# A transformer layer pair for four batches: one batch after another, or three batches side by side

### Which function is being tuned?

```python
# x: (4, 512, 128); ctx: (4, 154, 128); 16 heads of 8; 8 experts, 2 for each token
x = x + cross_attention(layernorm(x), ctx, ctx, mask)          # first attention, no projections
h = bit_linear(layernorm(x), w1)                               # feed-forward: 8-bit inputs, ternary weights
h = silu(depthwise_conv1d(h, conv_w, conv_b))                  # three taps along the sequence, 512 channels
x = x + bit_linear(h, w2)
x = x + cross_attention(layernorm(x) @ Wq.T + bq, ctx @ Wk.T + bk, ctx @ Wv.T + bv) @ Wo.T + bo   # second
z = layernorm(x)
comb = softmax(top2(-hyperbolic_distance(project(z @ Wp + bp), project(centroids))))   # expert choice
x = x + sum_e comb[:, e] * (gelu(z @ W1[e] + b1[e]) @ W2[e] + b2[e])
```

### What was edited?

The unit of the streams becomes a period. Period p has the first attention of batch a = p+1, the feed-forward part and the second attention of b = p, and the expert choice of m = p-1; p runs from -1 to 3, and the end follows as before. The instructions of the three batches are interleaved by hand on each engine. An expert tile of batch m is worked on one period later than its choice, at new named points. PSUM banks are given out anew: the convolution alternates between two banks (it had four), the down product has one bank (it had four), and the chain of the choice has one. The copies of the attention outputs `o_t` go from VectorE to ScalarE. The context buffer is doubled; `x_hi` and `x_lo` lie in `rows`.

```diff
-CONV_BANKS = (4, 1, 2, 3)
-DOWN_BANKS = (0, 4, 1, 2)
+CONV_BANKS = (4, 5, 4, 5)
+DOWN_BANK = 4
+CHAIN_BANK, LAST_CHAIN_BANK = 7, 4
...
+EARLY = 8
+SLOT_WORK = [slot_steps(0, SLOT_TILES), slot_steps(0, EARLY) + slot_steps(EARLY, SLOT_TILES), slot_steps(0, SLOT_TILES)]
+SLOT_POINTS = {
+    0: [((2, f"max_{n}"), 4 if n < 9 else 2) for n in range(12)] + [((2, "shift"), 45)],
+    1: [((3, "conv_3"), 2), ((3, "hidden_1"), 4), ((3, "hidden_3"), 2), ((3, "down"), 4), ((3, "norm2"), 3),
+        ((3, "query"), 3), ((3, "key_features"), 6)]
+       + [((3, f"max_{n}"), 2) for n in range(10)] + [((3, "shift"), 45)],
+    2: [((4, "outputs"), 6), ((4, "attention"), 2), ((4, "norm3"), 11), ((4, "projected"), 45)],
+}
...
+        def early(m, k):
+            return m == 1 and k < EARLY
+        def slot_bank(m, k):
+            if early(m, k):
+                return bank(k % 2)
             return bank(5 if k % 2 else 7)
+        def slot_out_bank(m, k):
+            return bank(2 if early(m, k) else 6)
+        def chain_bank(m):
+            return bank(LAST_CHAIN_BANK if m == DENSE else CHAIN_BANK)
+        def norm3_bank(m):
+            return bank(3 if m == DENSE else CHAIN_BANK)
+        def z_bank(m, n=1, at=0):
+            return bank((2 if m == DENSE else 6) + at, n)
...
+        def at_period(p):
+            return tuple(n if 0 <= n < BATCH else None for n in (p + 1, p, p - 1))
...
+            first_keys(0)
+            for p in range(-1, BATCH):
+                a, b, m = at_period(p)
+                if m is not None:
+                    split_rows(m)
+                    square(m)
+                if b is not None:
+                    residual(b)
+                if m is not None:
+                    scatter(m)
+                if a is not None:
+                    if a + 1 < BATCH:
+                        first_keys(a + 1)
+                    second_keys(a)
+                if p >= 2:
+                    gather(p - 2)
...
+            def copy_outputs(b, l, g):
+                wait(act, pv[l], b, g + 1)
+                nc.scalar.activation(o_t[:, g], bank(4 + g % 2), ACT.Copy).then_inc(o_out[l].sem, 1)
...
+            def period(p):
+                a, b, m = at_period(p)
+                first, second, choice = (n is not None for n in (a, b, m))
+                if choice:
+                    normalise(m, 1)
+                if first:
+                    maxima(a, 0, range(2))
+                if choice:
+                    third_residual(m)
+                if first:
+                    maxima(a, 0, range(2, 6))
+                if second:
+                    quantised_hidden(b, 0)
+                if first:
+                    maxima(a, 0, range(6, 8))
+                if second:
+                    quantised_hidden(b, 1)
+                if first:
+                    maxima(a, 0, range(8, 12))
+                if second:
+                    second_residual(b)
+                if choice:
+                    projection(m)
+                if second:
+                    if choice and m != DENSE:
+                        wait(dve, split, m, 2)
+                    layernorm(b, 2, x2, xn)
+                if choice:
+                    route_distances(m)
+                if second:
+                    second_query(b)
+                if p == DENSE:
+                    slot_adds(0)
+                if choice:
+                    route_ranks(m)
+                    route_weights(m)
+                    sort_choices(m)
+                elif second:
+                    sort_constants()
                     low_expert_weights()
-                copy_outputs(1, 0)
-                if not last:
-                    first_norm(b + 1)
-                for g in range(1, GROUPS):
-                    copy_outputs(1, g)
-                normalise(1)
-                wait(dve, o_mm, b, 1)
-                wait(dve, x2b_out, b, 1)
-                nc.vector.tensor_tensor(x3[:], bank(0).rearrange("p (t d) -> p t d", t=TILES), x2_bo[:],
-                                        ALU.add).then_inc(x3_out.sem, 1)
-                wait(dve, x3_out, b, 1)
-                layernorm(b, 3, x3, xn)
-                if not experts:
-                    centroid_constants()
-                if not last:
-                    bias_keys_values(b + 1)
+                else:
+                    make_bitnet_weights()
+                    make_taps()
+                    project_centroids()
+                if first:
+                    normalise(a, 0)
+                    first_residual(a)
+                if second:
+                    maxima(b, 1, range(2))
+                    if choice:
+                        start_sum(m)
+                    else:
+                        transpose_centroids()
+                        bias_rows()
+                    maxima(b, 1, range(2, 12))
+                    if not choice:
+                        centroid_constants()
+                if first:
+                    bias_keys_values(a)
+                    quantised_input(a)
+                    if a + 1 < BATCH:
+                        first_norm(a + 1)
+                    low_input(a)
...
+            def period(p):
+                a, b, m = at_period(p)
+                first, second, choice = (n is not None for n in (a, b, m))
+                if second:
+                    convolution(b, 0)
+                if choice:
+                    if first:
+                        wait(pe, k_ready[0], a, 1 + PER_GROUP)
+                    else:
+                        wait(pe, kv_out, b, 1)
+                    attention_transposes(m)
+                if first:
+                    if p < 0:
+                        token_scores(a, 0, 0)
+                        token_scores(a, 0, 1)
+                        key_features(a, 0)
+                        pe.wait_ge(s_bit, 2)
+                        nc.tensor.matmul(bank(5)[:, 0:2], ones[:], abs_sums[:], start=True, stop=True).then_inc(s_wsum, 1)
+                    else:
+                        first_maxima(a, range(2))
+                if second:
+                    convolution(b, 1)
+                if choice:
+                    output_product(m)
+                if first:
+                    first_maxima(a, range(2, 4))
+                if second:
+                    convolution(b, 2)
+                if first:
+                    first_maxima(a, range(4, 6))
+                if second:
+                    convolution(b, 3)
+                slots_at(p, "conv_3")
+                if choice:
+                    norm_transposes(m)
+                if first:
+                    first_maxima(a, range(6, 8))
+                if second:
+                    hidden_transposes(b, 0)
+                    hidden_transposes(b, 1)
+                    slots_at(p, "hidden_1")
+                if first:
+                    first_maxima(a, range(8, 10))
+                if second:
+                    hidden_transposes(b, 2)
+                if first:
+                    first_maxima(a, range(10, 11))
+                if second:
+                    hidden_transposes(b, 3)
+                    slots_at(p, "hidden_3")
+                if first:
+                    first_maxima(a, range(11, 12))
+                    feature_transposes(a, 0, TILES - 1)
+                if second:
+                    down_products(b)
+                slots_at(p, "down")
+                if first:
+                    wait(pe, q_out[0], a, TILES)
+                    wait(pe, masks, a, 2)
+                    score_pair(a, 0, 0)
+                    score_pair(a, 0, 1)
+                if choice:
+                    projection(m, a)
+                if first:
+                    for k in range(2, 5):
+                        score_pair(a, 0, k)
+                    if second:
+                        wait(pe, x2_out, b, TILES)
+                    weighted_values(a, 0, 0)
+                    score_pair(a, 0, 5)
+                slots_at(p, "norm2")
+                if second:
+                    norm2_transposes(b)
+                slots_at(p, "query")
+                if first:
+                    score_pair(a, 0, 6)
+                    if p < 0:
+                        pe.wait_ge(s_bit, 3)
+                    weighted_values(a, 0, 1)
+                if second:
+                    second_query(b)
+                if first:
+                    for k in range(7, PAIRS):
+                        score_pair(a, 0, k)
+                    weighted_values(a, 0, 2)
+                if second:
+                    q_transposes(b, 1)
+                slots_at(p, "key_features")
+                if first:
+                    weighted_values(a, 0, 3)
+                if choice:
+                    rank_choices(m)
+                if first:
+                    outputs_by_token(a, 0)
+                if second:
+                    if choice:
+                        if not first:
```

(184 more changed lines are left out.)

826 lines of the change are left out of this document (375 added, 451 removed).

### What did one profiled run look like?

One profiled execution on the slowest core, in us unless ns is written; L12 is line 12 of the kernel. 1 busy time (PEld: TensorE's weight loads), 2 busy tenths in 40 slices (PEclk: granted clock), 3 DMA queues, 4 the chain that ended last, 5 costly groups with the idle time before them and its releaser, 6 DMA issues.

```text
span 579.1 us, 9785 instructions
## 1 busy us (share of the span) xinstructions
PE 461.0 (80%) x3471; PEld 266.0 (46%) x3471; DVE 353.1 (61%) x1136; ACT 263.4 (45%) x448; POOL 101.1 (17%) x111
## 2 busy tenths in 40 slices
PE   1787475778892988798876898797889897999897
PEld 1222132135322386264225486183245774477786
DVE  7796666756858358258766458358675664248212
ACT  1356132533350364654643465662633646544242
POOL 4300004003005004004016313004034200005000
PEclk9999595596997799799998999799989998999899
DMA  6680100000003200000005100000003101011000
GB/s 182 212 242 1 53 1 0 1 1 1 0 1 93 64 1 21 19 2 19 1 8 171 29 20 20 18 3 18 1 22 111 25 19 37 1 33 38 19 1 19
DMA packets 31973, 22.14 MB, mean 38 GB/s; under 512 B 5672, under 2 KB 28472, under 8 KB 31928
## 3 DMA queue, kind: packets, MB, share of 16 engines
q1 hardware_dynamic: 29528, 17.90, 10.6%
q0 software_dynamic: 1536, 3.15, 1.8%
q10 hardware_dynamic: 864, 0.47, 0.3%
HBM read 13.98 MB, written 7.54 MB: 37 GB/s over the span
## 4 chain that ended last, share of the span: by engine, by line
PE 61%; DVE 25%; ACT 10%; issue 3%; DMA 1%; DVEq 0%; ACTq 0%
PE ps L1676 10%; DVE q_feat L1293 8%; PE ps L1518 5%; PE ps L1607 5%; ACT probs L784 5%; PE ps L1792 5%; PE ps L1710 3%; PE ps L1658 2%; PE ps L1661 2%; PE ps L1796 2%; PE ps L1757 2%; PE ps L1717 2%; PE ps L1655 2%; PE ps L1594 2%; PE ps L1595 2%
## 5 line engine op out<-in xcount | busy, mean ns | idle before, releaser
L1293 DVE TENSOR_REDUCE q_feat<-ps 128x6 f16<-128x924 f32 (+1 forms) x96 | 93.0, 1015 | 16.0 <-PE ps L1710 10.4
L784 ACT ACTIVATE probs<-ps 128x1024 f32<-128x1024 f32 x80 | 78.0, 1026 | 37.0 <-PE ps L1655 16.7
L1299 DVE COPY o_t<-ps 128x512 f32<-128x512 f32 x32 | 22.1, 691 | 62.9 <-PE ps L1676 62.7
L1607 PE MATMUL ps<-ew,hidden 128*128 x360 | 51.0, 287 | 0.0
L1710 PE MATMUL ps<-k_blocks,q_hi_t 64*128 64x462 f16 (+1 forms) x192 | 35.6, 382 | 18.2 <-DVE q_feat L1293 9.7
L1607 PEld LDWEIGHTS ps<-ew,hidden 128*128 128x128 f32 x360 | 44.6, 194 | 3.1 <-issue 2.5
L766 ACT ACTIVATE q_op<-ps 128x512 f16<-128x512 f16 x32 | 19.0, 595 | 55.6 <-PE ps L1696 55.6
L573 POOL DMA_INDIRECT slots_in<-rows,places x24 | 24.9, 1036 | 92.9 <-DVE tile_e L1148 57.1
L1594 PE MATMUL ps<-tile_hot,eb_rows 128*128 128x128 f16 x180 | 40.1, 223 | 0.9 <-issue 0.8
L1676 PE MATMUL ps<-probs,v_main 128*32 128x512 f32 x256 | 37.7, 663 | 3.5 <-ACT k_rest L721 3.4
L1595 PE MATMUL ps<-slot_t,ew_hi 128*128 128x128 f16 x180 | 40.2, 223 | 0.1
(11 more groups left out here) (306 smaller groups left out, 916.9 us busy)
## 6 DMA issues: line engine op xcount, KB each, us to landing
slot_rows<-slots_in SPq DMA_DIRECT2D x9, 256.0 KB, 3.6
slots_out<-hidden SPq DMA_DIRECT2D x9, 256.0 KB, 2.3
hidden<-moe_w_dram SPq DMA_DIRECT2D x1, 2048.0 KB, 8.8
slots_in<-slot_rows SPq DMA_DIRECT2D x2, 960.0 KB, 7.5
x_in<-x_dram SPq DMA_DIRECT2D x4, 256.0 KB
out_dram<-y_sum SPq DMA_DIRECT2D x4, 256.0 KB, 2.3
slot_rows<-slots_in SPq DMA_DIRECT2D x3, 192.0 KB, 4.5
slots_out<-hidden SPq DMA_DIRECT2D x3, 192.0 KB, 2.1
```

The lines of the kernel that those rows point to most:

```text
L784: nc.scalar.activation(probs[:, slot:slot + 2, :], bank(2 * (k % 2), 2).rearrange("p (c t) -> p c t", c=2), ACT.Exp).then_inc(exped[l].sem, 1)
L1293: nc.vector.tensor_reduce(shift[:, :, h0:h0 + n], scores.rearrange("p s (h k) -> p s h k", k=KEYS), AX_X, ALU.max, negate=True).then_inc(m ...
L1607: mm = nc.tensor.matmul(bank(6)[:, at:at + D], slot_hidden[:, k % 2, c], ew2_flat[:, c * D:][:, bass.ds(first_of[m, k], D)], start=(c == 0 ...
```

### What were the times without the change?

| | before |
|---|---|
| time, median of 3 runs | 585.18 us (580.07 to 585.55) |
| profiled execution: time, span | 581.12 us, 579.1 us |
| mean granted TensorE clock | 0.907 |
| busy: TensorE | 461.0 us (80%) |
| busy: VectorE | 353.1 us (61%) |
| busy: ScalarE | 263.4 us (45%) |
| busy: GpSimd | 101.1 us (17%) |
| chain that ended last, by engine | TensorE 61%, VectorE 25%, ScalarE 10%, issue 3%, DMA 1% |

### What was predicted before the run?

It took chained stages with no engine full as the bound, their waits to be filled by interleaving three batches. Periods -1 to 3 and the end summed as 72 + 86 + 95 + 115 + 88 + 94 = 550 us, range 520 to 588.

### What happened to the run time?

The kernel now needs 1.6% more time.

The new kernel takes 591.55 us (median of 12 runs, 587.04 to 595.73) against 583.62 us for the kernel before it on the same chip (579.56 to 586.11): a ratio of 1.0157, interval 1.012 to 1.0193. The profiled execution has a span of 590.6 us, and its mean granted clock is 0.879 (0.907 before).

The account below looks back on a forecast made before the run.

Parts of the forecast that it names:

- a sum of six terms: Whole kernel: periods -1 to 3 and the end, 72 + 86 + 95 + 115 + 88 + 94 = 550 us.
- VectorE needs 79 - 5.5 = 73 us a batch: VectorE in a batch: busy 79 us before, about 73 us once the output copies go to ScalarE.
- A batch without tiles needs 75 us of TensorE, so periods 0 and 1 take 86 and 95 us: Periods 0 and 1: TensorE's 105 us less 30 for 15 tiles; 86 us imperfectly interleaved, 95 with batch 0's choice added.
- Period 2, with 105 us of TensorE, takes 115 us: Period 2: a whole batch and 15 expert tiles, 105 us of TensorE work, take 115 us.
- Period 3, with 75 us of TensorE, takes 88 us: Period 3: without a first attention (30.8 us less), TensorE has 75 us of work and the period takes 88.
- At the end 15 tiles fill the routing chain: 94 us for 62: The end, after the periods: 62 us long before, it gets 15 tiles that fill its routing chain, 94 us.
- Period -1 ends near 72 us: The start: 57.5 us before the conversion stage plus an estimated 15 to quantise the input, near 72 us.
- The strongest way to lose: tiles left for the last three periods find TensorE idle early and full late: Periods 0-3 at 100, 110, 130, 100 us, end 98, in-order streams waiting on one another: 610 us; chance of slower 0.17.
- the case with a gain: Whole kernel: three interleaved batches fill each other's waits, 550 us; chance 0.73 of faster by over 1%.

### Why was the prediction wrong?

The forecast was 550 us, faster; the kernel took 591.55 us against 583.62, slower by 1.6%. Two costs ate what the interleaving had gained, each larger than the 8 us of loss. The main cause by size is where the expert tiles now stand: leaving out most of their products took 41.3 us off the new kernel's span and only 13.4 us off the old one's, a difference of 28 us. The second is that GpSimd's element work now runs beside VectorE's norm and quantising steps, which are on the path; taking it away is enough to make the new order the faster one: with all work kept and only GpSimd's stream reordered, the kernel took 579.22 us, 0.9929 of the kernel before (0.9888 to 0.9969), where the change as made stands at 1.0157. The forecast was a sum of six terms, period -1 to period 3 and the end; they came out too low by 6.0, 8.0, 0.9, 10.7, 10.4 and 4.6 us, together the 40.6 us between 550 and the span of 590.6.

- *VectorE needs 79 - 5.5 = 73 us a batch.* This step failed, not as a sum (VectorE was busy 72.7 and 68.9 us in periods 1 and 2) but in what it took for granted: that every other instruction keeps its time. The copies did leave (22.1 us), but VectorE's total fell by 10.5 us only. In the old kernel GpSimd waited for the second attention's scores before it added x2 and the bias and made the next keys, so these ran beside the score maxima: in turn 0 the bias sum at 94.67 us and the keys from 95.89 to 101.08 us, under the 12 maxima of 94.63 to 105.95. The change dropped that wait, which looked like a detail of the diff. Now GpSimd starts when x2 or the keys are ready, and that is when VectorE starts its norm: the norm's first step takes 664 ns on average instead of 295, and 170 with GpSimd's work moved. Such time lies on the chain: moving GpSimd away took 14.0 us off VectorE and 14.3 us off the span. The forecast had no term for this and no rival that named it.
- *A batch without tiles needs 75 us of TensorE, so periods 0 and 1 take 86 and 95 us.* TensorE was busy 76.9 and 77.5 us, near the 75; the periods took 94.0 and 95.9 us, and 90.3 and 91.1 with GpSimd moved. The idea that the chains of two batches fill each other's waits is right, only the fill in period 0 was put too high. That period 1 came out near 95 is in part luck, as 4.8 us of it are GpSimd's.
- *Period 2, with 105 us of TensorE, takes 115 us.* This step failed too. TensorE was busy 106.9 us, as forecast, but the period took 125.7, as long as a batch took in the old order. Of the 10.7 us missed, 5.4 went when GpSimd's work was moved. The rest is the tiles: the forecast let 15 of them add 20 us to period 1's 95, and they added 29.8 (95.9 to 125.7), or 29.2 with GpSimd moved, so none of their TensorE time was hidden. The sum was an average over the period, but the 15 tiles stand together in its second maxima: from 328 to 368 us TensorE is busy 39.0 of 40 us and VectorE 11.8, while TensorE has idled ahead of and behind it (5.4 of 24 and 7.1 of 26 us). Leaving out most of their products shortened the period by 16.0 us and TensorE's work by 16.1. The old kernel shows the price of bunching: with its tiles put at the same maxima and nothing else changed it took 661.25 us, some 28 us more for each batch, in part through a lower granted clock (0.81 instead of 0.95 over one batch). The banks leave little choice in the new order: beside a first attention, scores (0 to 3), convolution (4, 5), features (6) and the choice's chain (7) hold all eight. That this is what forces the bunch is read from the program; another layout was not tried, and what the fewer banks of convolution and down product cost by themselves was not run.
- *Period 3, with 75 us of TensorE, takes 88 us.* It took 98.4 us (393.6 to 492.0), TensorE busy 80.6 of them at a granted clock of 0.86. Its 15 tiles are dealt out over more points than those of period 2, yet from its first convolution to the output product leaving out most of their products saved 15.8 us, so dealing out alone doesn't hide them here. Why is open.
- *At the end 15 tiles fill the routing chain: 94 us for 62.* Right in kind: the end took about 99 us. But the routing chain has room for a part only. From the output product of batch 3 to the first dense product the old kernel took 11.5 us and the new one 30.4, with TensorE busy 19.6 of the last 19.7 us.
- *Period -1 ends near 72 us.* It ended at 78.0. In it GpSimd makes batch 1's keys, on top of VectorE's quantising: one step of 0.17 us took 1.74, two sets of four instructions that take 0.9 us otherwise took 2.32 and 3.33. With most of GpSimd's element work left out it ended at 70.4.
- *The strongest way to lose: tiles left for the last three periods find TensorE idle early and full late.* This was the right worry, and it named one of the two costs. Its prices for period 2, period 3 and the end (130, 100 and 98 us) are close to what came (125.7, 98.4 and 98.6). It was given too small a chance, since the case with a gain rested on periods taken as averages.

The two costs are enough to account for the missing gain: 8 us slower as measured, less 22 us that GpSimd's work cost (569.79 for 591.55 us with most of it left out, nothing in the old kernel), less 28 us (41.3 - 13.4), gives some 42 us faster. That the two add up is an estimate from these runs; both together were not run. That it lies near the 35 us that were forecast shows little, as the forecast had already charged the tiles 20 us in period 2 and 32 at the end. What the lower clock adds to the difference is open: idle products in TensorE's waits brought 584.22 us, about as much as the whole loss, but the old kernel has low stretches as well, and the same was not tried there.

### What carries over to other kernels?

When work is moved in time, look at what it will run beside on engines that share something, not only at what it waits for: a wait that looks needless may keep two engines apart, and dropping it can lengthen a chain with no wait to be seen, only by single instructions that take several times as long as their equals (1.14 us for 0.17) and end when another engine's does. And don't add up an engine's work over a period: filler is free only where the engine waits, so count the idle time at the very points where it is put; in the old order, thinning the tiles that were dealt out along the chain saved some 4.5 us a batch, and putting them all in one place cost 28.

### What did the runs show of the hardware that was not expected?

- A VectorE instruction on 128x4 elements, 0.17 us alone, took 1.14 to 1.90 us in the new kernel when a GpSimd instruction on SBUF data was under way, and ended with it, within 0.03 us, all eight times; each time GpSimd's had begun first. Reductions didn't mind: 37 of the 96 score maxima in the kernel before and 14 in the new one overlapped GpSimd's element work by 0.2 us or more, and none took longer than the 1.13 us of the longest that ran without it. These read PSUM; a reduction of SBUF data at 62.45 us took its usual 0.69 us too, beside a GpSimd instruction from 62.64 to 64.88. The Trainium skill, "SBUF — State Buffer", section "Who interferes with whom", says that VectorE and GpSimd share one pair of ports under an exclusive lock, that the one that issues second blocks for the whole instruction of the first, that `tensor_scalar` can enter a mode that takes this pair, and that `tensor_reduce` on trn2 never contends; this case's trace agrees, by the numbers just given.
- GpSimd's 17% of the span cost 22 us of time in one order of the program and none in the other (591.55 to 569.79 us with most of its element work left out, and a ratio of 1.0027 for the same cut in the old order).
- TensorE's mean granted clock fell to 0.57 in a stretch where it was busy 3.7 of 22.5 us (1.00 is 2.4 GHz; the lower level, 1.2 GHz, is 0.50), and with idle products, busy 17.2 of 22.5 us, it was 1.00 there. Dealt out, the expert tiles went with a higher clock as well: 0.95 over one batch in the old order, 0.85 with their products thinned and 0.81 with the tiles bunched.
